# Layer 0 of a four-layer graph network: column blocks outside, twelve accumulators kept in PSUM

## The chip, the cores and the metric

The kernel runs on one core of one Trainium2 chip. The metric is the device time of one execution in microseconds; the measured figure is the median of several executions.

## What is computed

There are 2,048 nodes with 256 features (x) and a sparse, positive adjacency matrix adj of 2,048 x 2,048 with a full diagonal. Four layers follow one another, each ending in a layer norm over the sum of its input and its branch:

```python
deg = adj.sum(1); dinv = (deg + 1) ** -0.5
x = layernorm(x + relu((dinv[:, None] * (adj + eye) * dinv[None, :]) @ x @ W0))      # layer 0
head = (adj > 0) / max(sqrt(count), eps); inc = adj + head                           # layer 1
x = layernorm(x + (inc @ x) / inc.sum(1))
x = layernorm(x + softmax(q @ k.T / 16 + 2 * adj) @ v)                               # layer 2
x = layernorm(x + multi_head_attention_with_mask(x, adj))                            # layer 3
```

The change is in layer 0. It needs the row sums of adj (deg) and, for layer 1, the counts of positive entries of each row.

## The kernel before

adj is cut into 16 tiles of 128 rows. The host also supplies adjT, in which each tile has each of its 128x128 blocks transposed, so that a tile of adjT can be the stationary operand of TensorE (PE). A product in float32 is made of three products of rounded parts: each operand is split into a high part (float32r) by ScalarE (ACT) and the remainder, the low part, by VectorE (DVE); PE adds hi x hi, hi x lo and lo x hi. Layer 0 sums, for each tile of 128 output rows, over 16 blocks j: the block of adjT times the operand z(j) = dinv * (x @ W0), itself kept split as opA_hi and opA_lo. z(j) needs the degrees of tile j.

Layer 0 runs in two parts. First four tiles of adjT are loaded whole, split and held (HELD = 4, `held_hi`, `held_lo`); PE gets their degrees and counts by products with a vector of ones (`held_sums`, L1061 to L1074, and `held_turn`). The other twelve tiles are streamed as rows of adj (`rows` on SyncE, L325); ACT sums each (L508) and DVE counts its positive entries (L708). GpSimd (POOL) turns a degree into dinv (L415 to L418). As each z(v) gets ready (product L1092, high part L519, low part L718) PE adds its share to four accumulators, one for each held tile (L1122 to L1127). Then the twelve tiles are loaded again, as adjT (`blocks0`, L333), split in four chunks of 512 columns (L547 on ACT, L728 on DVE), and summed one after the other (L1137 to L1139); the identity is added by two further products (L1198, L1199). Behind each tile come relu, the sum with x (L781), statistics (L733, L737), reciprocal root of the variance on POOL (L429, L431) and the norm (L744), in two buffers. Folded weights for layer 2 (`fold_rows`, `fold_products`, L1160 to L1188) and the product of value and output weights for layer 3 (L1103) are made on PE during layer 0. POOL also makes the reciprocal root of the counts (L423) for layer 1, whose incidence tiles DVE prepares by two operations per half tile (L754, L759); layer 1's matmuls are L1155.

Each engine works through its own program in order, with semaphores between them; SyncE's and ACT's DMA requests go out in the order of their programs. DMA runs on 16 engines, which serve both queues.

Of the kernel before, what the change touches and what calls it, by code (L numbers as in the profile page):

```python
# [28 lines left out]
P = 128  # L29
# [7 lines left out]
HELD = 4  # L37
# [10 lines left out]
Z_LAG = 3  # L48
# [51 lines left out]
def build(nc, x, xT, adj, adjT, adj_diag, w0, wqT, bq, wkT, bk, wvT, bv, hwk, hwq, hwv, hwvT, hwo, hwo_rows,  # L100
          ident_in, out):
    with ExitStack() as ctx:
# [15 lines left out]
        with nc.sbuf_tensor("opB_hi", [P, TILES, D], F32R) as opB_hi, \  # L118
                nc.sbuf_tensor("opB_lo", [P, TILES, D], F32R) as opB_lo, \
                nc.sbuf_tensor("edges", [P, CHUNKS, BLK], F32R) as edges:  # L120
            pass
# [21 lines left out]
        ident_r = sb("ident_r", [P, P], F32R)  # L143
        ones = sb("ones", [P, P])
        ones_r = sb("ones_r", [P, 1], F32R)
# [26 lines left out]
        branch = sb("branch", [P, D])  # L172
# [5 lines left out]
        rstd = sb("rstd", [P, 2, 1])  # L178
        xT_tile = sb("xT_tile", [P, 2, DC, P])
# [20 lines left out]
        row_slot = [raw[:, 0, :], raw[:, 1, :]] + [  # L200
            X[:, k * TILES // 2:(k + 1) * TILES // 2, :].rearrange("p t d -> p (t d)") for k in range(2)]

        held_hi, held_lo = ([half for buf in bufs for half in (buf[:, 0:N], buf[:, N:2 * N])] for bufs in (
            (keyT_hi[:, :, :].rearrange("p c n -> p (c n)"), opB_hi[:, :, :].rearrange("p t d -> p (t d)")),
            (keyT_lo[:, :, :].rearrange("p c n -> p (c n)"), opB_lo[:, :, :].rearrange("p t d -> p (t d)"))))
        held_acc = [wide[:, r, 0:D] for r in range(HELD)]


        held_rows_out = psum[0:1, CHUNKS:CHUNKS + 2, :]
        held_rows = xn[0:1, 0, :].rearrange("p (w i) -> p w i", w=2)  # L210
        held_columns = bank[0][:, 0:2]
        edges_flat = edges[:, :, :].rearrange("p q n -> p (q n)")
        xw_out = [bank[(v + 2) % 4][:, 0:D] for v in range(4)]
# [20 lines left out]
        xT_in, w_in, stage_vo_in, stage_qk_in = (sem(n) for n in ("xT_in", "w_in", "stage_vo_in", "stage_qk_in"))  # L234
        row_in = [sem(f"row_in{s}") for s in range(4)]
        row_summed, row_counted = sem("row_summed"), sem("row_counted")
        held_lo_done, held_summed, held_row, held_column, held_taken = (
            sem(n) for n in ("held_lo", "held_summed", "held_row", "held_column", "held_taken"))
        dve_held, pe_held = sem("dve_held"), sem("pe_held")
        consts, ones_ready, ident_ready = sem("consts"), sem("ones_ready"), sem("ident_ready")  # L240
# [8 lines left out]
        L0 = named("l0", "in0 in1 hi lo chunk_used acc branch y stats mv veps rstd xn")  # L249
# [39 lines left out]
        def operand_tiles(t, s):  # L289


            if not isinstance(t, int) or t > HELD + 2:
                return [(t - Z_LAG, (s - Z_LAG) % 4)]
            return [(v, v) for v in {HELD: (0,), HELD + 1: (1,), HELD + 2: (2, 3)}.get(t, ())]

        def next_split(t, s):

            if not isinstance(t, int) or HELD + 2 <= t < TILES:  # L300
                return [(t - HELD, s, q) for q in range(CHUNKS)]
            return [(0, 0, q) for q in range(CHUNKS)] if t == 0 else [None] * CHUNKS

        def late_split(t):

            return [(1, 1, q) for q in range(CHUNKS) if t == q + 1] if isinstance(t, int) else []

# [16 lines left out]
        def _(sp):  # L324
            def rows(t, s):  # L325
                wait(sp, row_summed, t - 3)
                wait(sp, row_counted, t - 3)
                held = isinstance(t, int) and t < HELD
                sp.dma_start(row_slot[s], (adjT if held else adj)[tile_cols(t), :]).then_inc(row_in[s], 16)
# [3 lines left out]
            def blocks0(n, s):  # L333
# [11 lines left out]
                if isinstance(n, int) and n == 1:  # L345
                    for dst, src in later_weights:
                        sp.dma_start(dst, src).then_inc(w_in, 16)
# [1143 lines left out]
```

## Time and profile before

| | us |
|---|---|
| median of 3 runs (544.69 to 545.57) | 545.02 |
| the profiled execution, its time | 548.0 |
| the profiled execution, its span | 546.1 |

The span is what the profiler saw from the first to the last instruction; the time of the same execution is 1.9 us above it. Times in the rows below count from the start of the span.

### The profile page before, as it was taken

Reading aid. Unit: us, or ns where it says so; the run is one execution under the profiler, and the core shown is the slowest. Engines: PE = TensorE matmul, PEld = TensorE weight load, DVE = VectorE, ACT = ScalarE, POOL = GpSimd, SP = SyncE. Lnnn points to the kernel's source line nnn. Section 1 sums busy time; section 2 is a strip of 40 time slices with the busy share of each in tenths; the row PEclk is TensorE's granted clock in tenths of the full one; section 3 lists DMA queues with packets and bytes.
Section 4 is the critical chain, followed back from the end, with each engine's and each line's share of the span. In section 5 each row is a group of like instructions: output and inputs, shape, how many; then the busy total and the mean of one; then the engine's idle time right before and its main releaser. Section 6 shows DMA issues by size and latency. Waiting matters only on the chain.

```text
span 546.1 us, 9835 instructions
## 1 busy us (share of the span) xinstructions
PE 511.8 (94%) x3254; PEld 460.2 (84%) x3254; DVE 362.9 (66%) x742; ACT 210.5 (39%) x335; POOL 121.5 (22%) x250
## 2 busy tenths in 40 slices
PE   1989998999999999999998899999999999999983
PEld 0569998999987888888886899999999999999972
DVE  3789955677789888889845456665555555565543
ACT  3468741444434643443312433333333333343310
POOL 0332321032212244344331011111111011111112
PEclk9999997999999999999998999999999999999987
DMA  9969874254444423433420222221222222222000
GB/s 354 385 245 388 341 304 155 85 202 174 154 154 155 155 91 139 154 122 108 155 77 1 77 79 88 73 75 43 82 77 86 86 86 86 86 86 86 11 11 21
DMA packets 13273, 72.89 MB, mean 133 GB/s; under 512 B 1856, under 2 KB 4160, under 8 KB 5184
## 3 DMA queue, kind: packets, MB, share of 16 engines
q1 hardware_dynamic: 12240, 68.04, 34.0%
q10 hardware_dynamic: 1008, 4.52, 2.0%
q8 instruction: 15, 0.25, 0.2%
q14 instruction: 10, 0.08, 0.0%
HBM read 70.46 MB, written 2.10 MB: 133 GB/s over the span
## 4 chain that ended last, share of the span: by engine, by line
PE 86%; DVE 8%; issue 2%; ACT 1%; POOL 1%; DMA 1%; ACTq 0%; POOLq 0%; DVEq 0%
PE psum L1155 18%; PE psum L1310 6%; PE psum L1312 6%; PE psum L1311 6%; PE psum L1225 5%; PE psum L1227 5%; PE psum L1226 5%; PE psum L1298 5%; PE psum L1139 3%; PE psum L1138 3%; PE psum L1137 3%; PE psum L1330 3%; PE psum L1092 2%; PE psum L1067 2%; PE psum L1127 1%
## 5 line engine op out<-in xcount | busy, mean ns | idle before, releaser
L1155 PE MATMUL psum<-X,incidences 128*128 128x256 f32 x512 | 118.0, 379 | 1.2 <-DVE incidences L759 1.2
L1155 PEld LDWEIGHTS psum<-X,incidences 128*128 128x128 f32 x512 | 93.8, 190 | 12.7 <-issue 1.7
L429 POOL TENSOR_TENSOR veps<-mv,ln_eps 128x1 f32<-128x1 f32 x48 | 12.2, 255 | 290.8 <-DVE mv L737 290.8
L1310 PE MATMUL psum<-opA_hi,part_hi 128*128 128x256 f32 x256 | 75.5, 295 | 0.0
L1312 PE MATMUL psum<-opA_hi,part_lo 128*128 128x256 f32 x256 | 72.5, 283 | 0.0
L1311 PE MATMUL psum<-opA_lo,part_hi 128*128 128x256 f32 x256 | 72.5, 283 | 0.0
L631 ACT ACTIVATE part_hi<-psum 128x512 fp32r<-128x512 f32 x64 | 36.6, 598 | 89.7 <-PE psum L1298 89.2
L1137 PE MATMUL psum<-opA_hi,part_hi 128*128 128x256 f32 x192 | 55.2, 288 | 0.0
L1225 PE MATMUL psum<-keyT_hi,q_hi 128*128 128x512 f32 x128 | 55.2, 431 | 0.0
L1138 PE MATMUL psum<-opA_lo,part_hi 128*128 128x256 f32 x192 | 54.9, 286 | 0.0
L1139 PE MATMUL psum<-opA_hi,part_lo 128*128 128x256 f32 x192 | 54.8, 286 | 0.0
L1227 PE MATMUL psum<-keyT_hi,q_lo 128*128 128x512 f32 x128 | 51.2, 400 | 0.0
L1226 PE MATMUL psum<-keyT_lo,q_hi 128*128 128x512 f32 x128 | 51.0, 398 | 0.0
L1310 PEld LDWEIGHTS psum<-opA_hi,part_hi 128*128 128x128 f32 x256 | 49.2, 192 | 0.5
L1311 PEld LDWEIGHTS psum<-opA_lo,part_hi 128*128 128x128 f32 x256 | 49.2, 192 | 0.4
L1312 PEld LDWEIGHTS psum<-opA_hi,part_lo 128*128 128x128 f32 x256 | 49.1, 192 | 0.0
L547 ACT ACTIVATE part_hi<-raw 128x512 fp32r<-128x512 f32 x48 | 29.9, 630 | 45.4 <-PE psum L1139 45.4
L825 DVE CUSTOM_DVE_ANT_0 raw<-psum,raw 128x512 f32<-128x512 f32 x64 | 42.6, 683 | 5.1 <-PE psum L1227 3.8
L904 DVE TENSOR_TENSOR part_lo<-psum,part_hi 128x512 fp32r<-128x512 f32 x64 | 43.3, 678 | 4.0 <-ACT part_hi L631 3.9
L728 DVE TENSOR_TENSOR part_lo<-raw,part_hi 128x512 fp32r<-128x512 f32 x48 | 32.3, 687 | 16.4 <-ACT part_hi L547 15.3
L910 DVE RECIPROCAL rsum<-wsum 128x1 f32<-128x1 f32 x16 | 2.6, 164 | 59.7 <-PE psum L1312 59.7
L651 ACT ACTIVATE raw<-raw,nmax 128x2048 f32<-128x2048 f32 x16 | 32.1, 2006 | 24.9 <-DVE nmax L937 24.8
(182 smaller groups left out, 1096.5 us busy)
## 6 DMA issues: line engine op xcount, KB each, us to landing
raw<-adjT_dram SPq DMA_DIRECT2D x30, 1024.0 KB, 4.8
raw<-adj_dram SPq DMA_DIRECT2D x22, 1024.0 KB, 4.9
X<-adj_dram SPq DMA_DIRECT2D x6, 1024.0 KB, 5.8
X<-adjT_dram SPq DMA_DIRECT2D x2, 1024.0 KB, 15.7
XT<-xT_dram ACTq DMA_DIRECT2D x1, 2048.0 KB, 19.3
X<-x_dram SPq DMA_DIRECT2D x2, 1024.0 KB, 6.4
out_dram<-out_tile SPq DMA_DIRECT2D x16, 128.0 KB, 1.7
stage<-hwvT_dram ACTq DMA_DIRECT2D x1, 512.0 KB, 6.4
```

What stands on the lines that cost most here:

```text
L825: nc.vector.tensor_tensor_reduce(out=part, in0=wide[:, q, :], in1=part, scale=2.0, scalar=LOWEST, op0=ALU.add, op1=ALU.max, accum_out=mx[: ...
L904: nc.vector.tensor_tensor(part_lo[:, q, :], bank[q % 2][:, :], f32(part_hi[:, q, :]), ALU.subtract).then_inc(L2["w_lo"], 1)
L1137: nc.tensor.matmul(acc_weighted[s], hi, opA_hi[:, j, :], start=j == 0, stop=False)
L1138: nc.tensor.matmul(acc_weighted[s], hi, opA_lo[:, j, :], start=False, stop=False)
L1139: last = nc.tensor.matmul(acc_weighted[s], lo, opA_hi[:, j, :], start=False, stop=False)
L1155: last = nc.tensor.matmul(acc_weighted[s], inc[s][:, j * P:(j + 1) * P], X[:, j, :], start=j == 0, stop=j == TILES - 1)
L1225: nc.tensor.matmul(wide[:, q, :], q_hi[:, c, cols], keyT_hi[:, c, keys], start=c == 0, stop=False)
L1226: nc.tensor.matmul(wide[:, q, :], q_hi[:, c, cols], keyT_lo[:, c, keys], start=False, stop=False)
L1227: last = nc.tensor.matmul(wide[:, q, :], q_lo[:, c, cols], keyT_hi[:, c, keys], start=False, stop=c == DC - 1)
L1310: nc.tensor.matmul(attended, hi, opA_hi[:, j, :], start=j == 0, stop=False)
L1311: nc.tensor.matmul(attended, hi, opA_lo[:, j, :], start=False, stop=False)
L1312: last = nc.tensor.matmul(attended, lo, opA_hi[:, j, :], start=False, stop=j == TILES - 1)
```

## The change

HELD becomes 12. The outer loop of layer 0 runs over the 16 column blocks j. In each step SyncE loads row tile j of adj (for the degrees and counts) and, from adjT, the blocks (i, j) of tiles 0 to 11, gathered into one stretch of 128 x 1,536; all 16 row tiles now come as rows. POOL adds the identity to the block on the diagonal; ACT and DVE split the 1,536 columns; PE adds the three products to all twelve accumulators, two of which share a PSUM bank. The degree sums by ones and the identity products go away. Tiles 12 to 15 are loaded whole afterwards and summed one by one (`rest_sum`). Relu, sum, statistics and norm of all 16 tiles come after the stream, in four buffers; the norm moves from DVE to ACT, with a third small operation on POOL (shift). x is loaded after the stream, in two halves; its transposed copy in four parts during it. The product of the value and output weights moves from the start to layer 1, tile 2, and the norms of layer 3's weights to its tile 14.

```diff
-HELD = 4
+HELD = 12
+REST = TILES - HELD
...
-        held_acc = [wide[:, r, 0:D] for r in range(HELD)]
...
+        row_slot = [X2[:, k * TILES // 2:(k + 1) * TILES // 2, :].rearrange("p t d -> p (t d)") for k in range(2)] + [
+            incidences[:, k, :] for k in range(2)]
+        col_blocks = adjT.rearrange("(ti pj) (tj pi) -> pj ti tj pi", pj=P, pi=P)
...
+        acc0 = [psum[:, i // 2, (i % 2) * D:(i % 2 + 1) * D] for i in range(HELD)] + [
+            psum[:, b, 0:D] for b in (6, 7, 0, 1)]
+        xw_out = [psum[:, 6 + s, 0:D] for s in range(2)]
...
+            def rows(j):
+                wait(sp, row_summed, j - 3)
+                wait(sp, row_counted, j - 3)
+                sp.dma_start(row_slot[j % 4], adj[tile_cols(j), :]).then_inc(row_in[j % 4], 16)
+            def columns(j):
+                wait(sp, col_lo, j - 1)
+                sp.dma_start(raw[:, j % 2, 0:HELD * P].rearrange("p (t i) -> p t i", i=P),
+                             col_blocks[:, 0:HELD, j, :]).then_inc(col_in[j % 2], 16)
...
+            def rest(r):
+                sp.wait_ge(row_summed, HELD + r + 1)
+                sp.wait_ge(row_counted, HELD + r + 1)
+                sp.dma_start(row_slot[r], adjT[tile_cols(HELD + r), :]).then_inc(rest_in[r], 16)
...
+            for j in range(TILES):
+                rows(j)
+                columns(j)
+                if j in (0, 3, 7):
+                    transposed_rows((j + 1) // 4 + 1)
+            rest(0)
+            rest(1)
+            input_rows(0)
+            rest(2)
+            rest(3)
+            input_rows(1)
+            for dst, src in later_weights:
+                sp.dma_start(dst, src).then_inc(w_in, 16)
+            for s, src in ((0, hwvT), (1, hwo)):
+                sp.dma_start(stage[:, s, :], src).then_inc(stage_vo_in, 16)
...
+            def add_ident(j):
+                pool.wait_ge(col_in[j % 2], loaded(j, j % 2))
+                block = raw[:, j % 2, j * P:(j + 1) * P]
+                nc.gpsimd.tensor_tensor(block, block, ident[:, :], ALU.add).then_inc(ident_added, 1)
...
+            for j in range(TILES):
+                if j < HELD:
+                    add_ident(j)
+                degree(j)
+            for r in range(REST):
+                pool.wait_ge(rest_in[r], 16)
+                block = row_slot[r][:, (HELD + r) * P:(HELD + r + 1) * P]
+                nc.gpsimd.tensor_tensor(block, block, ident[:, :], ALU.add).then_inc(rest_ident, 1)
...
+            for u in range(TILES):
...
+                wait(pool, L0["xn"], u - 3)
+                nc.gpsimd.tensor_scalar(shift0[:, b, :], mv0[:, b, 0:1], rstd0[:, b, :], -1.0, ALU.mult, ALU.mult)\
+                    .then_inc(L0["shift"], 1)
...
+                act.wait_ge(row_in[j % 4], loaded(j, j % 4, 4))
...
+                nc.scalar.activation(sign_out[:, :], row_slot[j % 4], ACT.Copy,
+                                     accum_out=deg[:, j:j + 1]).then_inc(row_summed, 1)
+            def columns_hi(j):
+                if j < HELD:
+                    act.wait_ge(ident_added, j + 1)
+                act.wait_ge(col_in[j % 2], loaded(j, j % 2))
+                wait(act, col_used, j - 1)
+                nc.scalar.activation(keyT_hi[:, j % 2, 0:HELD * P], raw[:, j % 2, 0:HELD * P], ACT.Copy)\
+                    .then_inc(col_hi, 1)
...
+            def rest_split_hi(r):
+                act.wait_ge(rest_ident, r + 1)
+                if r == 1:
+                    act.wait_ge(col_used, TILES - 1)
+                if r >= 2:
+                    act.wait_ge(L0["acc"], HELD + r - 2)
+                nc.scalar.activation(whole_hi[r], row_slot[r], ACT.Copy).then_inc(rest_hi, 1)
...
+            for j in range(TILES):
+                degree(j)
+                columns_hi(j)
+                operand_hi(j)
...
+            def relu(u):
+                act.wait_ge(L0["acc"], u // 2 * 2 + 2 if u < HELD else u + 1)
+                wait(act, L0["xn"], u - 3)
+                nc.scalar.activation(sum0[u % 4], acc0[u], ACT.Relu, scale=dinv[:, u:u + 1]).then_inc(L0["relu"], 1)
+            def norm0(u):
+                act.wait_ge(L0["shift"], u + 1)
+                nc.scalar.activation(X[:, u, :], sum0[u % 4], ACT.Identity, bias=shift0[:, u % 4, :],
+                                     scale=rstd0[:, u % 4, :]).then_inc(L0["xn"], 1)
+            rest_split_hi(0)
+            rest_split_hi(1)
+            for u in range(TILES):
+                relu(u)
+                if u == 4:
+                    rest_split_hi(2)
+                if u == 6:
...
+                if u == 8:
+                    rest_split_hi(3)
...
+                if u >= 2:
+                    norm0(u - 2)
+            norm0(TILES - 2)
+            norm0(TILES - 1)
...
+            def degree(j):
...
+                nc.vector.tensor_scalar(stage[:, :, :].rearrange("p s n -> p (s n)"), row_slot[j % 4], 0.0, 0.0,
+                                        ALU.is_gt, ALU.add, accum_out=count[:, j:j + 1]).then_inc(row_counted, 1)
+            def columns_lo(j):
+                dve.wait_ge(col_hi, j + 1)
...
+                nc.vector.tensor_tensor(keyT_lo[:, j % 2, cols], raw[:, j % 2, cols], f32(keyT_hi[:, j % 2, cols]),
+                                        ALU.subtract).then_inc(col_lo, 1)
...
+            for j in range(TILES):
+                degree(j)
+                columns_lo(j)
+                operand_lo(j)
...
+            def incidence_degrees():
+                dve.wait_ge(rcount_done, 1)
+                nc.vector.tensor_tensor(head_sum[:, :], count[:, :], rcount[:, :], ALU.mult).then_inc(degree_step, 1)
...
+            def sum_and_statistics(u):
...
+                dve.wait_ge(L0["relu"], u + 1)
+                nc.vector.tensor_tensor(sum0[b], sum0[b], X[:, u, :], ALU.add).then_inc(L0["y"], 1)
...
+            rest_split_lo(0)
+            rest_split_lo(1)
+            for u in range(TILES):
+                sum_and_statistics(u)
+                if u == 1:
+                    incidence_degrees()
+                if u == 5:
+                    rest_split_lo(2)
+                if u == 9:
+                    rest_split_lo(3)
+                if u == HELD:
...
+            def held_sum(j, i):
+                s, cols = j % 2, slice(i * P, (i + 1) * P)
+                nc.tensor.matmul(acc0[i], keyT_hi[:, s, cols], opA_hi[:, j, :], start=j == 0 and i % 2 == 0,
+                                 stop=False, skip_group_check=True)
...
+                return nc.tensor.matmul(acc0[i], keyT_lo[:, s, cols], opA_hi[:, j, :], start=False,
+                                        stop=j == TILES - 1, skip_group_check=True)
...
+            for j in range(TILES):
+                pe.wait_ge(col_lo, j + 1)
+                pe.wait_ge(z_lo, j + 1)
+                for i in range(HELD):
+                    last = held_sum(j, i)
...
+                    if i == 3 and j + 2 < TILES:
+                        transformed(j + 2)
+            def rest_sum(r):
+                pe.wait_ge(rest_lo, r + 1)
...
+                for j in range(TILES):
...
+            rest_sum(0)
+            rest_sum(1)
+            pe.wait_ge(L0["relu"], 8)
+            for k in range(2):
+                head_columns(k, k)
+            rest_sum(2)
+            pe.wait_ge(L0["relu"], HELD + 1)
+            fold_rows()
+            rest_sum(3)
+            pe.wait_ge(L0["relu"], HELD + 2)
+            fold_products()
...
+                    if q == 0 and isinstance(t, int) and t == 2:
+                        pe.wait_ge(stage_vo_in, 32)
+                        for c in range(DC):
```

## Rows read from the trace of the kernel before

**Rows 1.** The page's first part: busy us, share of the span, instructions

```profile
PE 511.8 (94%) x3254; PEld 460.2 (84%) x3254; DVE 362.9 (66%) x742; ACT 210.5 (39%) x335; POOL 121.5 (22%) x250
```

**Rows 2.** Stages: stretch, length, busy PE, PEld, DVE, ACT, POOL, PEclk, DMA share, GB/s

```profile
0.00:37.90 37.90, 24.28 (x101) 13.26 (x101) 23.70 (x22) 17.50 (x20) 8.76 (x21) 1.00 0.88 341
37.90:71.50 33.60, 33.60 (x247) 32.38 (x245) 30.77 (x43) 24.89 (x36) 10.76 (x22) 1.00 0.89 351
...
84.60:92.70 8.10, 6.50 (x35) 6.04 (x33) 5.54 (x13) 0.57 (x1) 1.48 (x4) 0.75 0.59 225
92.70:154.00 61.30, 61.30 (x502) 61.17 (x501) 42.33 (x84) 26.19 (x44) 11.82 (x18) 0.98 0.43 157
154.00:171.00 17.00, 14.76 (x69) 12.42 (x69) 16.32 (x25) 6.20 (x8) 2.54 (x5) 1.00 0.33 124
```

**Rows 3.** Timeline of PE: start, length, line, tiles, count, idle before

```profile
11.38 1.87 PE L1067 MATMUL psum<-keyT_hi,ones_r 128*1 128x512 f32 x4 [11.38 <-DVE keyT_lo L700]
...
19.38 1.09 PE L1067 MATMUL psum<-keyT_hi,ones_r 128*1 128x512 f32 x4 [0.25 <-DVE deg_count L693]
...
22.16 1.89 PE L1103 MATMUL psum<-stage 128*128 128x256 f32 x8
...
154.92 3.69 PE L1155 MATMUL psum<-X,incidences 128*128 128x256 f32 x16 [0.84 <-DVE incidences L759]
```

**Rows 4.** Chain that ended last: one product for z

```profile
39.90 0.87 PE psum L1092 x4
```

**Rows 5.** DMA queues from 21 to 23 us: packets, MB, share

```profile
DMA packets 190, 0.82 MB, mean 410 GB/s; under 512 B 0, under 2 KB 96, under 8 KB 96
...
q1 hardware_dynamic: 94, 0.77, 93.0%
q10 hardware_dynamic: 96, 0.05, 8.6%
```

**Rows 6.** DMA queue from 520 to 530 us: one output tile, with 16 completions

```profile
q1 hardware_dynamic: 144, 0.13, 3.7%
```

**Rows 7.** ACT by line and form, 0 to 170 us: busy, mean ns, idle before

```profile
L547 ACT ACTIVATE part_hi<-raw 128x512 fp32r<-128x512 f32 x48 | 29.9, 630 | 45.4 <-PE psum L1139 45.4
L508 ACT ACTIVATE sign_out<-raw 128x2048 bf16<-128x2048 f32 x6 | 11.5, 1910 | 2.2 <-DMA raw<-adj_dram 2.2
...
L519 ACT ACTIVATE opA_hi<-psum,dinv 128x256 fp32r<-128x256 f32 x8 | 3.7, 472 | 6.5 <-PE psum L1092 6.4
L562 ACT ACTIVATE branch<-psum,dinv 128x256 f32<-128x256 f32 x4 | 1.9, 475 | 5.7 <-PE psum L1127 3.5 <-DVE ysum L781 1.2 <-issue 0.9
```

**Rows 8.** DVE by line and form, 0 to 170 us

```profile
L728 DVE TENSOR_TENSOR part_lo<-raw,part_hi 128x512 fp32r<-128x512 f32 x48 | 32.3, 687 | 16.4 <-ACT part_hi L547 15.3 <-issue 1.0
L708 DVE TENSOR_SCALAR_CACHE_REDUCE part_lo<-raw 128x2048 fp32r<-128x2048 f32 x6 | 13.7, 2276 | 0.1
...
L733 DVE BATCH_NORM_STATS2 stats<-ysum 128x6 f32<-128x256 f32 x17 | 7.3, 428 | 0.6
L754 DVE SCALAR_TENSOR_TENSOR XT_low<-raw,psum 128x1024 f32<-128x1024 f32 x6 | 7.2, 1201 | 0.0
L781 DVE TENSOR_TENSOR ysum<-branch,X 128x256 f32<-128x256 f32 x16 | 6.8, 425 | 4.8 <-ACT branch L562 3.2
...
L700 DVE TENSOR_TENSOR keyT_lo<-raw,keyT_hi 128x2048 fp32r<-128x2048 f32 x2 | 4.6, 2293 | 9.3 <-ACT keyT_hi L504 9.3
...
L718 DVE SCALAR_TENSOR_TENSOR opA_lo<-psum,dinv,opA_hi 128x256 fp32r<-128x256 f32 x8 | 3.6, 474 | 0.0
L737 DVE BATCH_NORM_AGGREGATE mv<-stats 128x2 f32<-128x6 f32 x17 | 3.1, 182 | 3.0 <-DVE stats L733 2.7
```

**Rows 9.** POOL by line and form, whole span

```profile
L431 POOL TENSOR_TENSOR rstd<-veps,minus_half 128x1 f32<-128x1 f32 x48 | 29.9, 623 | 3.8
...
L429 POOL TENSOR_TENSOR veps<-mv,ln_eps 128x1 f32<-128x1 f32 x48 | 12.2, 255 | 290.8 <-DVE mv L737 290.8
...
L423 POOL TENSOR_TENSOR rcount<-count_safe,minus_half 128x16 f32<-128x16 f32 x1 | 3.3, 3285 | 2.5 <-DVE count_safe L723 2.5
```

More of the change, by code:

```diff
@@ L47 @@
 LOWEST = -3.0e38
-Z_LAG = 3
 FLAG_STEPS = 10
@@ L622, in step1 @@
                 if isinstance(t, int) and t == 3:
+                    act.wait_ge(wvo_ps, DC)
+                    for c in range(DC):
+                        nc.scalar.activation(wvo_sb[:, c, :], wvo_out[c], ACT.Copy).then_inc(wvo_ready, 1)
+                    act.wait_ge(wvo_ready, DC)
+                    for k, src in ((0, hwq), (1, hwk)):
+                        act.dma_start(stage[:, k, :], src).then_inc(stage_qk_in, 16)
+                if isinstance(t, int) and t == TILES - 2:
                     weight_norms()
@@ L1060, in _ @@
         def _(pe):
-            def held_sums(r):
-                wait(pe, held_taken, r)
-                pe.wait_ge(held_lo_done, r + 1)
-                for part in (held_hi[r], held_lo[r]):
-                    for q in range(CHUNKS):
-                        nc.tensor.matmul(held_rows_out[:, 0, :], ones_r[:, :], part[:, q * BLK:(q + 1) * BLK],
-                                         start=part is held_hi[r] and q == 0,
-                                         stop=part is held_lo[r] and q == CHUNKS - 1)
-                pe.wait_ge(row_counted, r + 1)
-                for q in range(CHUNKS):
-                    last = nc.tensor.matmul(held_rows_out[:, 1, :], ones_r[:, :], edges[:, q, :],
-                                            start=q == 0, stop=q == CHUNKS - 1)
-                last.then_inc(held_summed, 1)
@@ L1076, in held_turn @@
-            def held_turn(r):
-                pe.wait_ge(held_row, r + 1)
-                for w in range(2):
-                    last = nc.tensor.matmul(held_columns[:, w:w + 1], held_rows[:, w, :], ones[0:1, 0:1],
-                                            start=True, stop=True)
-                last.then_inc(held_column, 1)
-            def transformed(v):
-                wait(pe, z_lo, v - 3)
-                if v == 1:
-                    pe.wait_ge(wvo_ready, DC)
-                if v == 2:
-                    pe.wait_ge(held_taken, HELD)
+            def transformed(v):
+                wait(pe, z_lo, v - 1)
+                if v == 0:
+                    pe.wait_ge(w0_in, 16)
+                if v % SUB == 0:
+                    pe.wait_ge(xT_in[v // SUB], 16)
@@ L1279, in step1 @@
                         values(t - 2, s)
+                    if q == 0 and isinstance(t, int) and t == 2:
+                        pe.wait_ge(stage_vo_in, 32)
+                        for c in range(DC):
+                            for k in range(HK // P):
+                                last = nc.tensor.matmul(wvo_out[c], stage[:, 0, k * D + c * P:k * D + (c + 1) * P],
+                                                        stage[:, 1, k * D:(k + 1) * D], start=k == 0,
+                                                        stop=k == HK // P - 1)
+                            last.then_inc(wvo_ps, 1)
                     if q == 2 and active(t, 1):
```

335 lines of the change are left out of this document (87 added, 248 removed).

## The prediction

> **What bounds the kernel now.** I read the page first: TensorE (PE) is busy 511.8 of 546.1 us [rows 1], so the first question is whether that time is work or waiting spread thin. The stage table settles it [rows 2]. Up to 37.9 us PE issues only 101 matmul records, while the DMA engines are 88% busy: this is the degree work on the four held tiles. From 37.9 to 71.5 us the held sums run, 247 records in 33.6 us, 0.136 us each, and VectorE (DVE) is busy 30.8 of 33.6 us. From 92.7 to 154 us the other twelve tiles run, 502 records in 61.3 us, 0.122 us each: PE at its pace, DMA share 0.43. The fold at 84.6 to 92.7 us has 35 records in 8.1 us at a granted clock of 0.75, after the wait at 84.6 us. Layer 1 starts at 154.92 us [rows 3] and from then on PE is the bound. So layer 0 is two halves: one where DMA and DVE work and PE is thin, one where PE is full and DMA more than half idle. The change pushes PE work into the first half. What it is worth is when layer 1 starts; the later layers are unchanged but for one moved piece.
>
> **PE's work after.** A step j has 12 accumulators x 3 matmuls = 36 x 0.122 = 4.39 us, plus one x-times-weight product (four records, 0.87 us [rows 4]): 5.26 us, and 16 steps are 84.2 us. A tile left for later is 48 x 0.122 = 5.86 us, four are 23.4 us. Gone are 48 wide sums with ones, the turns and 32 identity matmuls; all of these but 24 identity matmuls (2.9 us) ran where PE had room. The 16 records of the value-times-output product move from the first 24 us into layer 1 at tile 2: 1.89 us for eight [rows 3], so +3.8 us for 16, in a stage where PE is the bound and nothing hides them. Their two copies and the weight norms land on ScalarE (ACT), which has room.
>
> **DMA's work after.** Per step: a row tile of 1 MB (eight 8 KB packets per engine) and a column block of 768 KB. In the block each partition gathers twelve runs of 512 B that lie 1 MB apart: 1,536 pieces, 96 per engine. Between 21 and 23 us the identity tile, which also comes in 512 B pieces, went through beside row tiles [rows 5]: 94 of the other queue's packets took 93.0% of 32 engine-us, 317 ns each; 96 small packets took 8.6%, 28.7 ns each. So a row tile is 8 x 0.317 = 2.53 us and a block 96 x 0.0287 = 2.75 us, together 5.28 us; sixteen are 84.5 us. The transposed x and its weight (2.36 MB) at the 410 GB/s of rows 5 add 5.8 us, the first byte comes after some 1.6 us (a share of 0.16 of a 10 us start, an estimate): the last block lands near 92 us.
> Bounds of a piece: below, the pure rate of an 8 KB packet, 317/16 = 19.8 ns; above, the 1 KB packets of an output store, 3.7% of 160 engine-us over 128 = 46 ns [rows 6]. I take 28.7 ns because it is the same size and direction; what it doesn't have is the jump of 1 MB from piece to piece, and no row of this trace has that.
> The row tiles here are contiguous and show no such penalty. The Trainium skill (DMA: Bandwidth & Descriptors, "Latency and other measured facts") speaks against this change: copies whose rows lie a large power of two apart ran at 207 GB/s (512 KiB pitch) down to 103 GB/s (4 MiB), and it calls the cause an inference. By my estimate from that, a block would be 3.8 to 7.6 us in place of 2.75, and the sum 17 to 78 us worse.
>
> **The other engines in the stream.** DVE per step: count 2.27, split of 1,536 columns between 0.69 (512) and 2.29 (2,048), so 1.75, operand 0.47: 4.5 us [rows 8]. ACT: degree 1.91 plus 0.2 for its accumulator read, split 1.48 between the rows for 512 and 2,048 columns, operand 0.47: 4.1 us [rows 7]. Both fit under 5.28. GpSimd (POOL) adds the identity to one 128x128 corner before the split; nothing shows that shape, so between 0.26 (its tiny add) and 0.73 us (bound chosen above its 0.62 us power [rows 9]); 0.5. It queues ahead of that step's degree, which the operand needs only after the split: covered. If DVE were at work on a split, the add could wait up to 1.75 us; in the bound below.
> A column block has two slots, so block j is asked for when block j-2 is split. On SyncE's queue the next row tile stands behind that wait. With two requests ahead (5.3 us of transfers) against add 0.5 + split 1.48 + 1.75 = 3.7 us plus the latency of a request, the engines should stay fed, with about a microsecond to spare.
>
> **End of the stream.** By DMA: 92 + 1.5 + 1.75 + 0.5 (operand) + 4.4 (last matmuls) = 100. By PE: first block landed near 10, added, split and matched with its operand by 14; 84.2 of work; and the first matmuls run slowly: four wide ones took 1.87 us at 11.38 us and 1.09 us at 19.38 us [rows 3], so one step extra at that ratio, +3.8: 102. Two bounds within 2 us; I take 103.
>
> **After the stream.** Five transfers of 2.53 us follow (two rest tiles, half of x, two rest tiles): 104.6 us. POOL serves its program in order: four identity adds, the last at 105, then the 3.29 us reciprocal root of the counts [rows 9], to 108.5, and only then the normalizations of layer 0. DVE meanwhile has two rest splits and two tiles' sums done, and stands in the incidence degrees, after tile 1, until 108.5; its three small operations end at 109. What is left on DVE: 14 tiles x (0.43 + 0.43 + 0.18 + 0.18 of waiting, [rows 8]) = 17, two splits of 2.29, four incidence operations of 1.2: 26.4 us, to 135.5. Between tiles stands a chain through ACT (relu 0.48), DVE (1.2), POOL (0.26 + 0.62 + about 0.26) and ACT again [rows 7 to 9], over four buffers, with rest splits queued on ACT between; 0.35 us per tile for that, 5 us: the last sum near 140.5. PE needs the key weights' copy, which DVE does behind tile 14, for the products of the fold (about 4 us, an estimate from the 6.5 us that PE was busy in their stretch at a clock of 0.75 [rows 2]): layer 1 starts near 141. Its last quarter of tile 0 needs tile 15 normalized, at 142: ready.
>
> **Sum.** 154.9 to 141 is -13.9; the product moved into layer 1 is +3.8: -10.1. The profiled execution has a span of 546.1 and a time of 548.0; it goes to 536.0 and 537.9. The median of the runs is 545.02, 3.0 under that execution, so 535. A difference under 0.2% (1.1 us) can't be told from none here.
>
> **Rivals.**
> A, the forecast, chance 0.40: 535.
> B, the tail is hidden, 0.15. If DVE's tail fits beside the four rest sums, PE decides: 103 + 23.4 + about 4.6 of fold and waits = 131; -23.9 + 3.8 = -20: 525. For it: POOL and DVE queues may be staggered better than I lay them. Against it: 26.4 us on DVE from 109 is arithmetic on rows.
> C, slower: the pieces cost more, 0.33. In the stream of twelve 512 B pieces a megabyte apart, DMA is the bound, so each ns of a piece costs 96 x 16 ns = 1.54 us. It decides from 10.1/1.54 = 6.6 ns more, 35.3 ns per piece, a block of 3.4 us (232 GB/s). At the 46 ns of rows 6: 6.95 us a step, +26.7: 562. For it: no row has the jump, and the 1 KB packets already cost 46. Against it: the 512 B packets that there are cost 28.7. Of the 0.33, 0.20 is for 546 to 562 and 0.13 for times past it. The Trainium skill's pitch rule (same page and section as above) would put it at 552 or far past 562; no row here bears it out.
> D, the stream stalls on its two slots, 0.12. If every second block waits out a split, 3.2 us per pair, +26; a part of that is likelier, 0.65 us a step, +10: 545, no change. For it: a request's latency isn't in my sum. Against it: two transfers stand ahead.
> That the change does nothing (the stages simply swapped) is D with its mean.
>
> **How the numbers follow.** Faster: A less a small part of its own spread, 0.38, B 0.15, D's better third 0.05: 0.58. No change: 0.07 (A's and D's middle, and C just at the break). Slower: C past the break 0.30, D's rest 0.05: 0.35. A's own range is 527 to 545. The range over the cases: B's lower part, 521, to C at the upper bound, 562; under 521 I leave 0.06, above 562 0.13.
>
> **What would show it.** Layer 1's first matmul at 141 (A), 131 (B), after 155 (C). The column block's packets: 29 ns a piece and a DMA share near 1 through the first 90 us (A, B); 35 and more (C); a share under 0.9 with idle between blocks (D). POOL's power after the fourth identity add at 105 to 108, and DVE idle about 4 us before the incidence degrees. PE idle some 6 us ahead of the third rest sum. The prediction is wrong if the stream ends outside 98 to 108 us, or if DVE isn't what the tail waits for.

## The result, and the profile after

The changed kernel takes 539.76 us (median of 4 runs, 539.45 to 541.52), the kernel before, on the same chip, 545.30 (544.69 to 548.59): a ratio of 0.9887, 95% interval 0.9852 to 0.9923. It is faster, by 5.5 us where 10 were forecast. In the experiments the kernel before itself lies between 541 and 551, so kernels are compared by their ratio to the kernel before, measured beside them, and by where layer 1 starts in the trace.

The page after: the engines' busy time, then the granted clock and DMA's busy share over 40 slices of 13.5 us.
```profile
span 539.6 us, 9229 instructions
PE 497.9 (92%) x3158; PEld 455.4 (84%) x3158; DVE 347.8 (64%) x678; ACT 224.7 (42%) x337; POOL 132.2 (25%) x282
PEclk9999999997899999999999999999999999999976
DMA  8999999990046234234310222222212122222000
```
DMA is now full for the first nine slices, to 121 us; before, its share from 92.7 to 154 us was 0.43 [rows 2]. PE is busy 13.9 us less than before [rows 1]. The stage table (each engine's busy time and record count, granted clock, DMA share, GB/s):
```profile
0.00:14.80 14.80, 3.75 (x8) 2.52 (x8) 3.98 (x4) 5.13 (x5) 1.70 (x12) 1.00 0.90 302
14.80:90.00 75.20, 69.22 (x513) 66.81 (x514) 56.65 (x53) 50.50 (x53) 14.20 (x37) 1.00 1.04 339
...
120.00:145.00 25.00, 20.36 (x130) 19.69 (x130) 21.30 (x41) 12.84 (x26) 16.98 (x34) 0.80 0.04 16
```
To 90 us PE and DMA run together, as the forecast had it. Between 120 and 145 us nothing is full, and the clock is 0.80. PE around layer 1's start (start, duration, line, idle time before and its releaser):
```profile
122.15 1.22 PE L1120 MATMUL psum<-qf,ones 128*128 128x128 f32 x4 [5.01 <-ACT xn L566]
...
133.68 0.66 PE L1140 MATMUL psum<-ident,wqT_sb 128*128 128x128 f32 x4 [2.48 <-ACT ysum L566]
...
141.88 1.03 PE L1151 MATMUL psum<-xT_tile,out_tile 128*128 128x256 f32 x4
...
145.76 7.15 PE L1129 MATMUL psum<-X,incidences 128*128 128x256 f32 x32
```
Layer 1 starts at 145.76, where it was 154.92 [rows 3]: 9.2 us earlier, not 13.9. The product that moved into layer 1 is one piece of the chain, 3.46 us: forecast 3.8.
```profile
162.93 3.46 PE psum L1250 x16
```
From layer 1's first matmul to the end of the span are 393.8 us (539.6 - 145.76), before 391.2 (546.1 - 154.92): 2.6 more, the product less 0.8. So nearly all of the miss is ahead of 145.76.

**The stream.** DVE's low part of a block's split (L719) runs once a step; seven of the 16:
```profile
13.11 1.76 DVE L719 TENSOR_TENSOR keyT_lo<-raw,keyT_hi 128x1536 fp32r<-128x1536 f32 x1 [4.37 <-ACT keyT_hi L521]
20.18 1.76 DVE L719 TENSOR_TENSOR keyT_lo<-raw,keyT_hi 128x1536 fp32r<-128x1536 f32 x1 [2.42 <-ACT keyT_hi L521]
25.32 1.76 DVE L719 TENSOR_TENSOR keyT_lo<-raw,keyT_hi 128x1536 fp32r<-128x1536 f32 x1 [0.79 <-ACT keyT_hi L521]
30.55 1.76 DVE L719 TENSOR_TENSOR keyT_lo<-raw,keyT_hi 128x1536 fp32r<-128x1536 f32 x1 [0.87 <-ACT keyT_hi L521]
37.74 1.76 DVE L719 TENSOR_TENSOR keyT_lo<-raw,keyT_hi 128x1536 fp32r<-128x1536 f32 x1 [2.84 <-ACT keyT_hi L521]
...
93.60 1.76 DVE L719 TENSOR_TENSOR keyT_lo<-raw,keyT_hi 128x1536 fp32r<-128x1536 f32 x1 [0.80 <-ACT keyT_hi L521]
98.78 1.76 DVE L719 TENSOR_TENSOR keyT_lo<-raw,keyT_hi 128x1536 fp32r<-128x1536 f32 x1 [0.83 <-ACT keyT_hi L521]
```
An even step takes 5.1 to 5.3 us (20.18, 25.32, 30.55; 93.60, 98.78), against 5.28 forecast; the twelve steps without a part of x lie between 4.35 and 6.18, with a mean of 5.30. The three in which a quarter of the transposed x comes between take 7.1 to 7.8 (30.55 to 37.74 is one), where the forecast's rates give 6.56. The 15 steps take 85.7 us. By the forecast's rates they are 15 x 5.28 and three quarters of x at 1.28 (0.52 MB at 410 GB/s): 83.0. So 2.7 us were lost on the way, nearly all in those three steps. The chain of waits (start, duration, what):
```profile
21.96 6.50 DMA raw<-adjT_dram
...
30.55 1.77 DVE keyT_lo L719
32.33 8.59 DMA raw<-adjT_dram
```
It goes from a split straight to the transfer that was waiting for its slot, and on through POOL, ACT and DVE to the next split: the loop over two slots. Experiment 3 tries how much of the loss that loop is.

The other part of the delay is at the start. The first block's low part starts at 13.11; two microseconds of add and high split stand ahead of it, so the block came near 11, where the forecast's rates give 8.8 (1.6 + 5.28 + first quarter of x 1.28 + weight 0.64). SyncE was held by its own issues there: of the first six, four took 0.40 to 0.61 us, but two took 3.80 and 6.25:
```profile
1.19 0.42 SPq L312 DMA_DIRECT2D raw<-adjT_dram  x1
1.65 3.80 SPq L318 DMA_DIRECT2D XT<-xT_dram  x1
...
6.62 6.25 SPq L307 DMA_DIRECT2D incidences<-adj_dram  x1
```
These issues are not what made the first block late. Its own request was out at 1.61 us, ahead of both; and in experiment 1, whose blocks come in long runs, the same six take 0.66 us at most, while the first low part starts at 14.06, later still:
```profile
1.65 0.66 SPq L317 DMA_DIRECT2D XT<-xT_dram  x1
```
DMA was full from 3 us on and moved 300 GB/s from 6 to 9 us, where the forecast took 410 for x and the weight; why stays open.

2.2 and 2.7 make the last block about 5 us late: it landed at 97.2 (its split starts at 97.26), forecast 92.

**The tail.** POOL after the stream:
```profile
99.80 1.05 POOL L427 TENSOR_TENSOR X<-X,ident 128x128 f32<-128x128 f32 x1 [2.21 <-DMA X<-adjT_dram]
103.05 2.45 POOL L427 TENSOR_TENSOR X<-X,ident 128x128 f32<-128x128 f32 x1 [2.19 <-DMA X<-adjT_dram]
108.03 2.07 POOL L427 TENSOR_TENSOR incidences<-incidences,ident 128x128 f32<-128x128 f32 x1 [2.53 <-DMA incidences<-adjT_dram]
110.50 0.46 POOL L427 TENSOR_TENSOR incidences<-incidences,ident 128x128 f32<-128x128 f32 x1 [0.41 <-DMA incidences<-adjT_dram]
110.93 2.92 POOL L430 TENSOR_TENSOR rcount<-count_safe,minus_half 128x16 f32<-128x16 f32 x1
113.81 0.19 POOL L452 TENSOR_TENSOR veps<-mv,ln_eps 128x1 f32<-128x1 f32 x1
...
121.20 2.14 POOL L452 TENSOR_TENSOR veps<-mv,ln_eps 128x1 f32<-128x1 f32 x1 [1.17 <-DVE mv L790]
```
The order is the forecast's: four adds, the root of the counts, then layer 0's normalizations. The first of these is at 113.81 instead of 108.5: 5.3 late. From there to layer 1 it is 32.0 us; the forecast had 32.5. Part of the chain that ended last, from that stretch:
```profile
127.10 0.59 ACT X L571
127.69 0.37 ACT ysum L566
128.08 0.46 DVE ysum L784
...
129.43 2.14 POOL veps L452
131.65 0.62 POOL rstd L454
...
135.47 0.21 PE psum L1113
```

### The profile page after: what moved, and what is told of

Same layout as the page of the kernel before. It is cut to its first block, busy times and chain, and to the rows that moved or that the text cites. A ratio compares the mean times of both kernels' runs of the same rounds, so it can differ in the third digit from the quotient of the medians.

```text
span 539.6 us, 9229 instructions
## 1 busy us (share of the span) xinstructions
PE 497.9 (92%) x3158; PEld 455.4 (84%) x3158; DVE 347.8 (64%) x678; ACT 224.7 (42%) x337; POOL 132.2 (25%) x282
## 4 chain that ended last, share of the span: by engine, by line
PE 71%; DMA 13%; DVE 5%; ACT 3%; POOL 3%; issue 2%; SPq 1%; POOLq 0%; DVEq 0%; ACTq 0%
PE psum L1129 21%; DMA raw<-adjT_dram 11%; PE psum L1286 6%; PE psum L1284 6%; PE psum L1285 6%; PE psum L1191 5%; PE psum L1193 5%; PE psum L1192 5%; PE psum L1272 5%; PE psum L1304 3%; DMA incidences<-adjT_dram 2%; DVE keyT_lo L719 2%; ACT keyT_hi L521 2%; POOL veps L452 1%; DVE stage L712 1%
## 5 line engine op out<-in xcount | busy, mean ns | idle before, releaser
L1284 PE MATMUL psum<-opA_hi,part_hi 128*128 128x256 f32 x256 | 76.1, 297 | 0.0
L1286 PE MATMUL psum<-opA_hi,part_lo 128*128 128x256 f32 x256 | 73.1, 285 | 0.0
L1285 PE MATMUL psum<-opA_lo,part_hi 128*128 128x256 f32 x256 | 73.1, 285 | 0.0
L1084 PE MATMUL psum<-opA_hi,keyT_hi 128*128 128x256 f32 x192 | 58.1, 303 | 8.9 <-DVE opA_lo L725 8.8
L436 POOL TENSOR_TENSOR veps<-mv,ln_eps 128x1 f32<-128x1 f32 x32 | 6.4, 200 | 227.5 <-DVE mv L747 227.5
L1088 PE MATMUL psum<-opA_hi,keyT_lo 128*128 128x256 f32 x192 | 54.9, 286 | 0.0
L1086 PE MATMUL psum<-opA_lo,keyT_hi 128*128 128x256 f32 x192 | 54.8, 286 | 0.0
L1084 PEld LDWEIGHTS psum<-opA_hi,keyT_hi 128*128 128x128 f32 x192 | 37.2, 194 | 11.2 <-DVE keyT_lo L719 10.4
L719 DVE TENSOR_TENSOR keyT_lo<-raw,keyT_hi 128x1536 fp32r<-128x1536 f32 x16 | 28.1, 1758 | 23.2 <-ACT keyT_hi L521 23.2
```

What stands on the lines that cost most here:

```text
L1084: nc.tensor.matmul(acc0[i], keyT_hi[:, s, cols], opA_hi[:, j, :], start=j == 0 and i % 2 == 0, stop=False, skip_group_check=True)
L1086: nc.tensor.matmul(acc0[i], keyT_hi[:, s, cols], opA_lo[:, j, :], start=False, stop=False, skip_group_check=True)
L1088: return nc.tensor.matmul(acc0[i], keyT_lo[:, s, cols], opA_hi[:, j, :], start=False, stop=j == TILES - 1, skip_group_check=True)
L1284: nc.tensor.matmul(attended, hi, opA_hi[:, j, :], start=j == 0, stop=False)
L1285: nc.tensor.matmul(attended, hi, opA_lo[:, j, :], start=False, stop=False)
L1286: last = nc.tensor.matmul(attended, lo, opA_hi[:, j, :], start=False, stop=j == TILES - 1)
```

## Experiments

Each one edits the changed kernel. Times are medians, in brackets the lowest and highest run; a ratio is to the kernel before, measured beside it, with its 95% interval. Code is cut to the lines that matter; ... in it marks what is left out.

**1 and 2. Are the pieces dear, and does their distance matter?** A host-side copy of the twelve tiles gives each block's partition one run of 6 KB (e1), or keeps the 512 B pieces and puts them 64 KB apart instead of 1 MB, and neighbouring partitions 512 B apart instead of 8 KB (e2).
```
e1: colT=adj.reshape(TILES, P, TILES, P)[:HELD].transpose(2, 3, 0, 1).reshape(N, HELD * P)
-   sp.dma_start(raw[:, j % 2, 0:HELD * P].rearrange(...), col_blocks[:, 0:HELD, j, :])
+   sp.dma_start(raw[:, j % 2, 0:HELD * P], colT[tile_cols(j), :])
e2: colT=adj.reshape(TILES, P, TILES, P)[:HELD].transpose(2, 0, 3, 1).reshape(-1, P)
+   col_blocks = colT.rearrange("(tj ti pj) pi -> pj tj ti pi", pj=P, ti=HELD)
+   sp.dma_start(raw[:, j % 2, 0:HELD * P].rearrange(...), col_blocks[:, j, 0:HELD, :])
```


> The host lays a further copy of the twelve tiles out so that each column block's partition is one run of 6 KB in place of twelve runs of 512 B; nothing else changes. Theory 1 (the 16 DMA engines pace the stream, each 512 B piece costing about 28 ns): a block falls from 2.7 to about 1.9 us of engine time, the stream is no longer DMA's but PE's (5.27 us a step from 15 us on, end near 102 to 103 in place of 105), and the last rest tile, which now lands at 110.5 us, lands at or before 102; the whole tail moves up 6 to 10 us: 530 to 534 us against 539.8. Theory 2 (the two slots pace it: a block is asked for only when the one before the last is split): the request still waits for the split, gain under 3 us: 537 to 540. Theory 3 (the tail is bound by PE or DVE from the end of the stream alone): gain 2 to 3 us, as the stream's end.

> The host lays the copy out so that the blocks still come as 512 B pieces, but the twelve pieces of a partition lie 64 KB apart in place of 1 MB, and neighbouring partitions 512 B apart in place of 8 KB. Theory 1 (the price is that of a piece, wherever it lies): the same time as the changed kernel, 539 to 541 us. Rival (a large power-of-two distance slows the reads): blocks faster than the 2.7 us they take, a gain of up to 16 x 0.8 us on the stream and several us on the time.

e1: 534.57 us (532.44 to 535.96), ratio 0.978 (0.9707 to 0.9853); layer 1 at 140.59. e2: 540.15 (538.94 to 541.33), ratio 0.9887 (0.9817 to 0.9958); layer 1 at 145.65. The distance shows no effect. Long runs are worth 5.2 us, and then DMA no longer sets the pace at the end; this row of ScalarE in e1 shows the last block waiting for PE to free the split's buffer:
```profile
92.19 1.49 ACT L520 ACTIVATE keyT_hi<-raw 128x1536 fp32r<-128x1536 f32 x1 [0.97 <-PE psum L1087]
```
The 15 steps take 79.7 us there (low parts from 14.06 to 93.71), PE's 15 x 5.26 = 78.9.

**3. The two slots.** A third one in the upper half of `X`, which is free until x is loaded.
```
+ col_slot = [raw[:, 0, :], raw[:, 1, :], X[:, TILES // 2:TILES, :].rearrange("p t d -> p (t d)")]
- wait(sp, col_lo, j - 1)
+ wait(sp, col_lo, j - 2)
```


> Column blocks get a third slot (half of X, which is loaded after the stream), so that block j is asked for when block j-3 is split. Theory 1 (DMA engines saturated in the stream): time to landing grows by what the request goes out earlier, 539 to 541 us. Theory 2 (two slots pace the stream): the stream ends 4 us or more earlier, 533 to 536 us.

537.27 us (534.72 to 538.89), ratio 0.9825 (0.9749 to 0.99); layer 1 at 143.69, 2.1 earlier. The low parts run from 13.29
```profile
13.29 1.76 DVE L720 TENSOR_TENSOR keyT_lo<-raw,keyT_hi 128x1536 fp32r<-128x1536 f32 x1 [4.52 <-ACT keyT_hi L522]
...
96.46 1.76 DVE L720 TENSOR_TENSOR keyT_lo<-raw,keyT_hi 128x1536 fp32r<-128x1536 f32 x1 [0.84 <-ACT keyT_hi L522]
```
to 96.46: 83.2 us, the 83.0 of the forecast's rates. The change, e2 with its other distance, and the six experiments that leave the stream as it is (e4 to e7, e10, e11) are eight traces with two slots: their 15 steps take 84.3 to 85.7 us, and the last low part starts at 97.75 to 98.78. With three slots both are below all eight. So two slots cost 1.1 to 2.5 us, the change's own trace is the longest of the eight, and with three the pieces cost what the forecast took. The stream ends 2.3 us earlier, not the 4 or more that its expectation had. The time's interval overlaps that of the change, and layer 1 starts at 144.09 in e6 with the stream untouched; the slots show in the stream alone.

**4. The start of the tail.** The root of the counts goes ahead of the third identity add; it needs the counts alone, ready at 101.
```
  for r in range(REST):
+     if r == 2:
+         pool.wait_ge(degree_step, 1)
+         nc.gpsimd.tensor_tensor(rcount[:, :], count_safe[:, :], minus_half[:, :], ALU.pow)...
      ...
- (the same two statements behind the loop)
```


> On GpSimd the 2.9 us reciprocal root of the counts goes ahead of the third rest tile's identity add, where the engine waits for the transfer anyway; nothing else changes. If the tail runs through GpSimd from the last rest tile's landing (110.5 us), its normalizations start 2.9 us earlier and layer 1 starts 2 to 3 us earlier: 537 to 538 us. If the tail is set by the rest splits and the sums on PE, no more than 0.5 us: 539 to 540.

536.17 us (533.57 to 536.25), ratio 0.9798 (0.9727 to 0.987). The root runs while the last two rest tiles are still coming; shown behind it are the last identity add and the first normalization:
```profile
102.36 2.92 POOL L427 TENSOR_TENSOR rcount<-count_safe,minus_half 128x16 f32<-128x16 f32 x1
109.30 0.46 POOL L431 TENSOR_TENSOR incidences<-incidences,ident 128x128 f32<-128x128 f32 x1 [2.01 <-DMA incidences<-adjT_dram]
109.72 0.19 POOL L452 TENSOR_TENSOR veps<-mv,ln_eps 128x1 f32<-128x1 f32 x1
```
The first normalization is at 109.72, 4.1 earlier, and layer 1 at 141.64, 4.1 earlier. 2.9 of it is the root; the rest tiles also came 1.2 us earlier in this trace, which the edit doesn't touch. A shift of POOL's first normalization passes to layer 1 in full here and in e1 (5.2 and 5.2); in e3 3.1 us gave 2.1.

**5. The last two rest splits earlier**, both right after tile 1's sum, and PE's last two rest sums ahead of the head columns.
```
- if u == 4: rest_split_hi(2)        - if u == 8: rest_split_hi(3)
+ if u == 2: rest_split_hi(2); rest_split_hi(3)
- if u == 1: incidence_degrees()     - if u == 5: rest_split_lo(2)     - if u == 9: rest_split_lo(3)
+ if u == 1: rest_split_lo(2); rest_split_lo(3); incidence_degrees()
```


> The splits of the third and fourth rest tile go ahead on ScalarE (behind relu 2) and VectorE (behind tile 1's sum, ahead of the incidence degrees), and PE sums both before the two head-column products and the fold's transposes; nothing is left out. Where PE's idle stretches in the tail (5.0 us ahead of the head columns, 2.5 us ahead of the transposes) and the slow matmuls behind them set layer 1's start (145.8 us), it moves to about 142 us and the time to 536. Where the tail is one chain through GpSimd and VectorE, the splits only change place and the gain is under 1.5 us: 538 to 540.

540.39 us (538.94 to 541.19), ratio 0.9904 (0.9868 to 0.994): no gain, a little past both expectations. The root on POOL now falls beside the splits on DVE and takes 4.96 us in place of 2.92, and though layer 1 starts at 144.06, its first matmuls run at half the clock: 0.774 us at most, against 0.462 in the change (L1126 here):
```profile
110.23 4.96 POOL L430 TENSOR_TENSOR rcount<-count_safe,minus_half 128x16 f32<-128x16 f32 x1
```
```profile
L1126 PE MATMUL psum<-X,incidences x72: 379/379/774, 144.1 to 162.0; 128*128 128x256 f32 x72
```

**6. The product put back into a gap.** PE computes the value-output product ahead of the head columns, where it stood idle for 5.01 us, and not in layer 1. ScalarE's two copies of it come forward too, into its program behind relu 6.
```
+ pe.wait_ge(stage_vo_in, 32)
+ (the sixteen matmuls of wvo_out, taken out of layer 1 at tile 2)
  pe.wait_ge(L0["relu"], 8)
```


> The value-times-output product goes from layer 1's tile 2 to PE's 5 us gap ahead of the third rest sum, into the free halves of two PSUM banks, its two copies to ScalarE behind the head diagonals. By the sum of the prediction it costs 3.8 us in layer 1, and 1.9 us would be hidden at least: 536 to 538 us, layer 1 starting where it did (145.8) and ending 3.6 us earlier from its start. If layer 1 is not bound by PE at tile 2, no gain: 539 to 540.

536.52 us (534.68 to 537.65), ratio 0.9841 (0.9807 to 0.9875): 3.2 us less by the medians, 2.5 by the ratios, though the intervals overlap a little. From layer 1's first matmul to the end are 388.7 us in its trace, against 393.8. The term of 3.8 was real, and avoidable.

**7 and 8. Together.** e7 has the edits of e4 and e5; e8 those of e1, e4, e5 and e6.

> The earlier root of the counts (-4.1 us at layer 1's start by itself) together with the earlier rest splits. If the two act on one chain, less than their sum: 534 to 536 us. If PE's waits in the tail are a second bound behind GpSimd's, the gains add up: 531 to 533.

> Contiguous blocks, the earlier root, the earlier rest splits and the product ahead of the head columns together. From the single gains, 5.2 us (blocks) + 4.1 (root) + 1 to 4 (splits) + 2 to 3.6 (product), less what they share: 526 to 531 us, below both kernels; layer 1 from about 133 us on. If a bound behind them takes over (VectorE's 26 us of sums, splits and incidence operations from the third rest tile on), 530 to 533.

Both miss their expectations by far. e7: 540.28 us (538.80 to 543.60), ratio 0.9911 (0.9883 to 0.9939): with the early splits the gain of e4 is gone. From 120 to 145 us PE's granted clock is 0.78, in e4 0.87, and layer 1's first matmuls take up to 0.774 us, as in e5.

e8: 543.06 (541.14 to 544.88), ratio 0.9942 (0.9916 to 0.9968): above the change by the medians, the intervals just overlapping, and worse than three of its four edits alone. Two of the edits stand in each other's way. PE now makes the product behind all four rest sums, and ScalarE's copies of it stand ahead of the later normalizations: ScalarE waits 10.48 us for PE, and DVE 11.33 us for ScalarE.
```profile
127.55 0.66 ACT L586 ACTIVATE wvo_sb<-psum 128x256 f32<-128x256 f32 x2 [10.48 <-PE psum L1169]
129.09 0.42 DVE L782 TENSOR_TENSOR xn<-xn,X 128x256 f32<-128x256 f32 x1 [11.33 <-ACT xn L565]
```
PE has worked without a gap until then; now it has little left, stands idle while the late normalizations run, and what follows is slow. PE's rows in e8, and its stages:
```profile
135.73 1.12 PE L1136 MATMUL psum<-ident,wqT_sb 128*128 128x128 f32 x4 [5.90 <-ACT ysum L565]
142.39 2.05 PE L1147 MATMUL psum<-xT_tile,out_tile 128*128 128x256 f32 x4 [4.70 <-DVE xT_tile L802]
```
```profile
127.00:146.00 19.00, 6.80 (x28) 5.48 (x27) 14.28 (x33) 10.56 (x23) 9.03 (x25) 0.63 0.00 1
```
```profile
145.00:165.00 20.00, 20.00 (x78) 17.42 (x78) 9.96 (x15) 8.83 (x15) 2.13 (x6) 0.72 0.28 106
```
Four fold products take 2.05 us that take 1.03 in the change; layer 1 starts at 150 and runs on at a granted clock of 0.72 to 165 us, where the change has 1.00. So e8 pays for a wait in ScalarE's program and for a low clock behind it; how much for each wasn't separated. e5 and e7, which have the early splits without the product, show a low clock without that wait.

**9 and 10. Without the early splits.** e9 has the edits of e1, e4 and e6; e10 those of e4 and e6, with no new layout.

> Contiguous blocks, the root of the counts ahead of the third identity add, and the value-output product ahead of the head columns; the rest tiles' splits stay where the change has them. Alone these gave about -5.2, -3.6 and -3.2 us against 539.8. Theory: they lie in three places one behind the other (the stream, the start of the tail, layer 1), so they add: 527 to 529, ratio 0.965 to 0.970, layer 1's first matmul near 136 to 138 with no product in it. It was the early splits that cost the time when all four edits were together: PE was done with its sums and idled at a low clock. Rival: any shortening of the stream with the product moved forward leaves PE idle in the tail, and the clock falls as it did with all four: 537 or more, PEclk under 0.8 between 120 and 145 us.

> The root of the counts earlier and the product in the gap, with the adjacency read as in the change (pieces of 512 B). Theory that the tail's chain and the product are separate terms: 539.8 - 3.6 - 3.2 = 533, ratio 0.976 to 0.980, layer 1 near 141 to 142. Rival: the product, now ahead of the head columns on PE, delays what the tail waits for, and the two edits together give no more than one of them: 536 to 537, ratio 0.983.

e9: 527.71 us (526.63 to 533.16), ratio 0.9633 (0.9604 to 0.9663). e10: 533.79 (530.92 to 536.29), ratio 0.9743 (0.9708 to 0.9779). In the times they add up: alone the edits gave 1.07%, 0.89% and 0.46% off the change's 0.9887, together 0.9645 for e9 and 0.9752 for e10. PE is at a clock of 0.93 between 120 and 145 us in e9, against 0.80 in the change:
```profile
120.00:145.00 25.00, 22.38 (x156) 21.48 (x155) 20.56 (x37) 14.82 (x30) 12.84 (x27) 0.93 0.00 1
```
The one trace of e9 is of its slowest run (533.16), and in it the edits do not add up: layer 1 starts at 140.78, where 136 to 138 was expected and e1 alone has 140.59. The product's second weight lands only at 114.3 us, PE makes the product then, and ScalarE stands before its copies for 5.17 us (3.65 in e10, 0.67 in e6), with the normalizations behind it. The longest gap of PE after that is 2.62 us.
```profile
114.32 3.72 PE L1168 MATMUL psum<-stage 128*128 128x256 f32 x16 [1.35 <-DMA stage<-hwo_dram]
118.07 0.66 ACT L585 ACTIVATE wvo_sb<-psum 128x256 f32<-128x256 f32 x2 [5.17 <-PE psum L1168]
```
What the five faster runs of e9 do differently is in no trace, and copies placed later in ScalarE's program weren't tried. e9 has the lowest time told of here, e10 the lowest of those tried that leave the input's layout alone.

**11 and 12. Why a POOL operation of 0.19 us takes 2.14.** DVE's low part of a rest tile as four operations of 512 columns (e11), and the same on top of e9 (e12).
```
- nc.vector.tensor_tensor(whole_lo[r], row_slot[r], f32(whole_hi[r]), ALU.subtract)...
+ for q in range(CHUNKS):
+     cols = slice(q * BLK, (q + 1) * BLK)
+     nc.vector.tensor_tensor(whole_lo[r][:, cols], row_slot[r][:, cols], f32(whole_hi[r][:, cols]), ALU.subtract)...
```


> The low part of each rest tile in four operations of 512 columns on DVE in place of one of 2,048; nothing else. Theory: GpSimd's small operations took 2.14 us where they fell beside the 2.26 us split, because they ended only with it. With four short ones none of layer 0's first GpSimd operations beside a rest split is over 1 us. Layer 1 starts 0 to 2 us earlier, 538 to 540 (ratio 0.985 to 0.990). Rival: the stretch has another source (the operation's own input came late, or any work of DVE slows it): they still take about 2.1 us there.

> The contiguous blocks, the root ahead of the third identity add, the product ahead of the head columns, and the rest tiles' low parts in four operations of 512 columns each on DVE. The short operations alone gave about -2.4 us beside the change. Theory: GpSimd is on the tail's chain here too (two of its operations took 2.14 us beside a rest split), so they give 1 to 3 us more: 525 to 527, ratio 0.958 to 0.962. Rival: with the tail started earlier PE's own work sets layer 1's start, and nothing more comes: 527 to 528, ratio 0.963 as without it.

e11: 537.33 us (536.54 to 539.75), ratio 0.9819 (0.9779 to 0.9858); layer 1 at 142.9, 30.2 us behind the first normalization instead of 32.0. Beside the four short operations, no normalization step is held for as long as 2.14 us:
```profile
120.15 0.54 POOL L452 TENSOR_TENSOR veps<-mv,ln_eps 128x1 f32<-128x1 f32 x1 [1.17 <-DVE mv L793]
120.77 0.88 POOL L454 TENSOR_TENSOR rstd<-veps,minus_half 128x1 f32<-128x1 f32 x1
121.75 1.08 POOL L458 TENSOR_SCALAR shift<-mv,rstd 128x1 f32<-128x1 f32 x1
```
e12: 529.04 us (524.97 to 530.62), ratio 0.9709 (0.9663 to 0.9755); its profiled run has layer 1 at 136.1, and no operation of POOL's normalizations there takes over 1.5 us. Its ratio is 0.8% above that of e9, the intervals just touching: on top of the other three the expected 1 to 3 us did not come.

## Why the prediction was about right, and where it was off

**PE's work, the pieces, the DMA rate.** Right. A step without a part of x takes 5.30 us in the mean, and with a third slot the whole stream runs at the sum's rate. Rival C, dearer pieces, needed 35.3 ns. With all 5.41 us of a mean step between 14.8 and 90 us (1.835 MB at 339 GB/s) less the row tile's 2.53 counted to the 96 pieces, one is 30 ns at most. The Trainium skill's pitch rule (DMA: Bandwidth & Descriptors, "Latency and other measured facts": copies of 16 KiB rows that lie a large power of two apart from partition to partition ran at 207 GB/s down to 103, where 214 is its full rate) isn't borne out for pieces of 512 B a megabyte apart within a partition: experiment 2 changes the distance and not the time. The forecast's estimate of 17 us at the least from that rule was no price of the pitch, since 207 is nearly that full rate.

**The step that failed in size: "the last block lands near 92 us".** It landed at 97.2. 2.7 us are lost on the way; the loop over two slots, which the forecast judged covered "with about a microsecond to spare" (rival D, in part), is 1.1 to 2.5 of them by experiment 3. About 2.2 are the start, taken as 1.6 us to the first byte and then full rate; the trace has 302 GB/s to 14.8 us. Long issues on SyncE are not its cause (experiment 1 has none of them and the same delay); what is stays open.

**The tail.** The order on POOL was right, and the late stream arrives nearly in full: first normalization 5.3 late, layer 1 4.8 late. Of the forecast's two signs of being wrong one did not come: the stream ends at 105.5, within 98 to 108. The other did: DVE isn't what the tail waits for. The forecast had DVE's 26.4 us of work as what sets the length. DVE is busy 25.7 us between 113.81 and 145.76, so the work was sized right, but of the 19.9 us of chain to 133.68 only 2.2 lie on DVE, against 8.1 on POOL and 4.7 on ACT (in 4.7 more the chain waits for nothing that the profile shows). From there PE alone decides: transposes, last rest sum and fold, 12.1 us without a gap, the first part at 0.21 us a matmul where 0.12 is the rule. That the length agrees, 32.0 us against 32.5, is luck. The forecast's bound lies close behind, though: in e10, with PE's clock at 1.00 there, and in e11, the chain does go along DVE for most of the stretch from 127 to 140 us. DVE's copy of the key weights, forecast as the last wait, was done at 140.2, before PE came to its fold at 141.88. PE's gap ahead of the third rest sum is 5.01 us (forecast 6); DVE's wait at the incidence degrees 1.61 (forecast 4), since its own splits were late as well. Two operations of POOL that took 2.14 us instead of 0.19 were in no row that the forecast used.

**The product.** 3.8 forecast, 3.46 in the trace, 2.5 to 3.2 won back in experiment 6.

**Sum.** Forecast -13.9 + 3.8 = -10.1; the two profiled executions give -9.2 + 3.5 - 0.8 = -6.5 (548.0 to 541.5), of which the last 0.8 lies in the later layers and isn't explained; the medians give -5.5. The rest between these is the spread of single runs. Rival B, the hidden tail, is refuted by the chain; C by the step's time and experiment 2. A's sum held but for the 5 us by which the stream is late; A's reason for the tail did not.

## What to carry to other kernels

Sum up a stream with its start and its slot loop (release, request, transfer, split) as terms of their own, for rates that are right to a per cent still leave both out. In a tail of small operations look for the first one that stands behind an unrelated long one on its queue: moving the root of the counts gave 0.9% where the whole change gave 1.1%. And before putting edits together, read in each engine's program what will stand ahead of what: the product and the early sums, put together, held ScalarE for 10.48 us, and four edits together (e8) were slower than three of them (e9).

## What the runs showed of the hardware

A small operation on POOL stretches to the end of a long one on DVE with two inputs in SBUF: 2.14 us at 121.20 in the change, while DVE's split ran from 121.03 to 123.29; with four short splits it is 0.54, and 0.88 and 1.08 for the two after it. The Trainium skill (SBUF — State Buffer, "SBUF: two separate sides") tells of this as an exclusive lock on a port pair that both engines use, held for the whole instruction; the trace agrees (0.19 against 2.14, and 2.92 against 4.96 for the root in experiment 5, which starts 0.28 us behind a split). The next split in experiment 5, though, starts while that root still runs and takes its usual 2.29 us, which a lock held for the whole of the root doesn't explain.
```profile
121.03 2.26 DVE L731 TENSOR_TENSOR keyT_lo<-incidences,keyT_hi 128x2048 fp32r<-128x2048 f32 x1
```

The clock: PE idle for 5.90 and 4.70 us in e8, with little work between, is followed by half-speed matmuls (0.774 us for what takes 0.379) well into layer 1, and its granted clock is 0.63 from 127 to 146 us and 0.72 from 145 to 165. In the change, with gaps of 5.01 and 2.48 us and a whole rest sum between them, and in e9, with a longest gap of 2.62, it is at 1.00 from 145 to 165.
